# Squares and sums of some norms on VectorE, and stand-in products in more places, with new orders

## The diff under test

For the pairs 0 and 1 of norm a, the units 0 and 1 of the norms c, d and f, and the last pair of norm r, the squares and their sums are computed on VectorE, right after the centring, by one product with accumulation for each block of 64 features. ScalarE then begins at the logarithm. A second kind of stand-in, "busy" (128x128 by 128x128, into a part of a PSUM tile that is not read), may stand between the pieces of attention and experts. The counts of "idle" go from 692 to 928 in all, and 433 of "busy" are new. The orders of all four engines, and VectorE's list of small filler delays, are laid anew; the work in them is otherwise the same.

```diff
+SUMS_BY_VECTOR = {"a": (0, 2), "c": (0, 2), "d": (0, 2), "f": (0, 2), "r": (PAIRS - 1, PAIRS)}
...
+            def stand_by(_, many):
+                for _ in range(many):
+                    pe.matmul(ps_y[:, 3 * P:4 * P], still[:, 0:P], still[:, 0:P], start=False, stop=False, skip_group_check=True)
...
             def norm_root(tag, n, done, rows):
-                steps = act_root[tag]
-                act.wait_ge(*done.of(f"{tag}_cen", n))
-                for m in range(rows.start, rows.stop):
-                    last = act.activation(squared[:, m, :], cen[:, m, :], ACT.Square, accum_out=lnt[:, 1, m:m + 1])
-                last.then_inc(*steps.step("sum"))
-                act.wait_ge(*steps.of("sum", n))
+                if summed_by_vector(tag, n):
+                    act.wait_ge(*dve_sum[tag].of("sum", n))
+                else:
+                    act.wait_ge(*done.of(f"{tag}_cen", n))
+                    ...
...
             def centre(src, spare, tag, i, steps, between=None, rows=slice(0, 4)):
...
+                if summed_by_vector(tag, i):
+                    dve.wait_ge(*steps.of(f"{tag}_cen", i))
+                    for m in range(rows.start, rows.stop):
+                        last = dve.scalar_tensor_tensor(spare[:, m, :], cen[:, m, :], 1.0, cen[:, m, :], ALU.mult, ALU.mult,
+                                                        accum_out=lnt[:, 1, m:m + 1])
+                    last.then_inc(*dve_sum[tag].step("sum"))
+                    fill()
```

The end of TensorE's order, before and after (values of the last pair, then the last feed-forward layer):

```diff
-idle:1.6 ffT:2 idle:1.6 val:3.0 idle:1.92 val:3.1 v1:3 spread:0 val:3.2 val:3.3 val:3.4 val:3.5 val:3.6 val:3.7
-val:3.8 val:3.9 val:3.10 val:3.11 val:3.12 val:3.13 spread:1 val:3.14 val:3.15 val:3.16 y1T:3 yn1T:3 proj1:3 spread:2
-h3T:3 route:3 ffz0:3 spread:3 ffz1:3 ffo:3 ffT:3
+proj1:2 h3T:2 route:2 score:3.6 ffz0:2 ffz1:2 ffo:2 ffT:2 score:3.7 v1:3 spread:0 spread:1 val:3.0 idle:3.6 val:3.1
+idle:3.33 val:3.2 idle:3.7 val:3.3 idle:3.45 val:3.4 idle:3.17 val:3.5 idle:3.7 val:3.6 spread:2 idle:3.143 val:3.7
+idle:3.12 val:3.8 idle:3.7 val:3.9 idle:3.7 val:3.10 idle:3.7 val:3.11 idle:3.7 val:3.12 idle:3.7 val:3.13 idle:3.7
+val:3.14 idle:3.7 val:3.15 idle:3.7 val:3.16 idle:3.6 y1T:3 idle:3.4 yn1T:3 idle:3.6 proj1:3 idle:3.44 h3T:3 idle:3.7
+route:3 ffz0:3 ffz1:3 spread:3 ffo:3 ffT:3
```

More of the change, by code:

```diff
@@ L160 @@
 POOL_PARTS = ["rq1", "rk1", "rc1", "rq2", "rk2", "rc2"]
-ACT_ROOT = ["sum", "log", "root", "square"]
+ACT_ROOT = ["log", "root", "square"]
+SUMS_FIRST = {"a": 2, "c": 2, "d": 2, "f": 2, "r": 0}
+SUMS_BY_VECTOR = {"a": (0, 2), "c": (0, 2), "d": (0, 2), "f": (0, 2), "r": (PAIRS - 1, PAIRS)}
 ROOTS = "abcdfgr"
@@ L245 @@
-val:3.8 val:3.9 val:3.10 val:3.11 val:3.12 val:3.13 spread:1 val:3.14 val:3.15 val:3.16 y1T:3 yn1T:3 proj1:3 spread:2
-h3T:3 route:3 ffz0:3 spread:3 ffz1:3 ffo:3 ffT:3
+tok:0.0 idle:3.8 tok:0.1 idle:3.11 tok:0.2 idle:3.16 tok:0.3 tok:0.4 wc:0.0 idle:3.5 tok:0.5 idle:3.51 tok:0.12
+idle:3.6 tok:0.13 v0:0 idle:3.5 tok:1.0 idle:3.8 tok:1.1 wc:0.1 idle:3.13 tok:1.2 idle:3.16 tok:1.3 idle:3.11 tok:1.4
+rows:0.0 rows:0.1 idle:3.1 tok:1.5 rows:0.2 idle:3.2 a:0.0 rows:0.3 rows:0.4 a:0.1 rows:0.5 rows:0.6 a:0.2 a:0.3 a:0.4
@@ new lines @@
+rows:0.7 a:0.5 tok:1.12 a:0.6 a:0.7 tok:1.13 a:0.8 tok:2.0 a:0.9 tok:2.1 a:0.10 y0T:0 a:0.11 yn0T:0 a:0.12 tok:2.2
+proj0:0 a:0.13 a:0.14 a:0.15 tok:2.3 hn1T:0 gate:0 tok:2.4 gT:0 a:0.16 a:0.17 x:0.0 x:0.1 y0T:1 tok:2.5 yn0T:1 x:0.2
+x:0.3 proj0:1 x:0.4 x:0.5 x:0.6 x:0.7 busy:0.8 hn1T:1 x:0.8 x:0.9 rows:1.0 gate:1 busy:0.23 x:0.10 busy:0.3 rows:1.1
+tok:2.12 x:0.11 rows:1.2 x:0.12 x:0.13 x:0.14 x:0.15 rows:1.3 gT:1 busy:0.10 x:0.17 x:1.0 x:1.1 moeT:0 rows:1.4 x:1.2
+x:1.3 x:1.4 x:1.5 busy:0.1 x:1.6 busy:0.3 rows:1.5 busy:0.1 x:1.7 rows:1.6 x:1.8 x:1.9 busy:0.7 hn2T:0 rows:1.7 x:1.10
@@ new lines @@
+qk1:0 v0:1 x:1.11 x:1.12 tok:2.13 x:1.13 x:1.14 busy:0.1 x:1.15 busy:0.9 a:1.0 a:1.1 busy:0.11 x:1.17 fheads:0 a:1.2
+moeT:1 busy:0.1 score:0.0 a:1.3 score:0.1 a:1.4 busy:0.3 a:1.5 score:0.2 busy:0.2 a:1.6 busy:0.4 hn2T:1 a:1.7 a:1.8
+busy:0.1 a:1.9 qk1:1 busy:0.18 a:1.10 a:1.11 busy:0.3 a:1.12 score:0.3 busy:0.8 a:1.13 a:1.14 a:1.15 busy:0.11
+fheads:1 a:1.16 a:1.17 idle:3.5 score:0.4 idle:3.11 score:0.5 idle:3.17 score:0.6 idle:3.11 score:0.7 idle:3.11 y0T:2
+idle:3.7 rows:2.0 idle:3.4 yn0T:2 rows:2.1 idle:3.1 proj0:2 rows:2.2 rows:2.3 idle:3.7 rows:2.4 idle:3.24 hn1T:2
@@ new lines @@
+idle:3.6 gate:2 rows:2.5 idle:3.17 rows:2.6 idle:3.6 rows:2.7 idle:3.23 gT:2 idle:3.6 tok:3.0 x:2.0 x:2.1 v0:2 x:2.2
+tok:3.1 x:2.3 x:2.4 tok:3.2 x:2.5 x:2.6 tok:3.3 val:0.0 x:2.7 x:2.8 tok:3.4 x:2.9 tok:3.5 x:2.10 x:2.11 x:2.12 x:2.13
+x:2.14 x:2.15 val:0.1 busy:0.12 tok:3.12 a:2.0 tok:3.13 a:2.1 x:2.17 v1:0 a:2.2 moeT:2 val:0.2 a:2.3 a:2.4 a:2.5
+val:0.3 busy:0.16 val:0.4 busy:0.14 val:0.5 a:2.6 a:2.7 val:0.6 busy:0.3 hn2T:2 a:2.8 a:2.9 qk1:2 a:2.10 a:2.11
+val:0.7 a:2.12 busy:0.10 val:0.8 busy:0.16 val:0.9 a:2.13 a:2.14 busy:0.10 a:2.15 a:2.16 val:0.10 a:2.17 idle:3.9
@@ new lines @@
+heads:1 val:0.11 y0T:3 score:1.0 score:1.1 yn0T:3 proj0:3 score:1.2 val:0.12 rows:3.0 val:0.13 score:1.3 rows:3.1
+val:0.14 rows:3.2 score:1.4 hn1T:3 score:1.5 score:1.6 score:1.7 gate:3 val:0.15 rows:3.3 val:0.16 rows:3.4 rows:3.5
+y1T:0 yn1T:0 gT:3 rows:3.6 proj1:0 rows:3.7 x:3.0 x:3.1 v0:3 x:3.2 h3T:0 x:3.3 route:0 x:3.4 x:3.5 x:3.6 ffz0:0
+busy:0.5 x:3.7 x:3.8 ffz1:0 x:3.9 busy:0.11 x:3.10 x:3.11 ffo:0 x:3.12 busy:0.43 ffT:0 v1:1 x:3.13 x:3.14 busy:0.9
+val:1.0 busy:0.4 x:3.15 a:3.0 a:3.1 busy:0.1 x:3.17 moeT:3 a:3.2 a:3.3 val:1.1 a:3.4 busy:0.26 val:1.2 a:3.5 a:3.6
@@ new lines @@
+busy:0.15 a:3.7 hn2T:3 a:3.8 val:1.3 qk1:3 val:1.4 a:3.9 val:1.5 a:3.10 val:1.6 a:3.11 a:3.12 busy:0.5 val:1.7 a:3.13
+busy:0.11 a:3.14 a:3.15 busy:0.1 a:3.16 busy:0.13 a:3.17 heads:2 y0T:4 val:1.8 score:2.0 yn0T:4 score:2.1 val:1.9
+proj0:4 score:2.2 score:2.3 val:1.10 val:1.11 val:1.12 hn1T:4 score:2.4 gate:4 val:1.13 val:1.14 val:1.15 score:2.5
+gT:4 score:2.6 val:1.16 score:2.7 y1T:1 yn1T:1 x:4.0 x:4.1 proj1:1 x:4.2 x:4.3 busy:0.4 x:4.4 x:4.5 h3T:1 x:4.6
+route:1 busy:0.1 x:4.7 x:4.8 ffz0:1 busy:0.16 ffz1:1 x:4.9 ffo:1 x:4.10 busy:0.31 ffT:1 x:4.11 x:4.12 v1:2 x:4.13
@@ new lines @@
+val:2.0 x:4.14 x:4.15 val:2.1 busy:0.14 val:2.2 busy:0.14 val:2.3 x:4.17 moeT:4 idle:3.91 val:2.4 hn2T:4 idle:3.6
+qk1:4 val:2.5 idle:3.86 val:2.6 idle:3.7 val:2.7 idle:3.18 val:2.8 idle:3.9 heads:3 score:3.0 val:2.9 score:3.1
+val:2.10 val:2.11 val:2.12 score:3.2 val:2.13 score:3.3 val:2.14 val:2.15 val:2.16 y1T:2 score:3.4 yn1T:2 score:3.5
+proj1:2 h3T:2 route:2 score:3.6 ffz0:2 ffz1:2 ffo:2 ffT:2 score:3.7 v1:3 spread:0 spread:1 val:3.0 idle:3.6 val:3.1
+idle:3.33 val:3.2 idle:3.7 val:3.3 idle:3.45 val:3.4 idle:3.17 val:3.5 idle:3.7 val:3.6 spread:2 idle:3.143 val:3.7
@@ L247 @@
+idle:3.12 val:3.8 idle:3.7 val:3.9 idle:3.7 val:3.10 idle:3.7 val:3.11 idle:3.7 val:3.12 idle:3.7 val:3.13 idle:3.7
+val:3.14 idle:3.7 val:3.15 idle:3.7 val:3.16 idle:3.6 y1T:3 idle:3.4 yn1T:3 idle:3.6 proj1:3 idle:3.44 h3T:3 idle:3.7
+route:3 ffz0:3 ffz1:3 spread:3 ffo:3 ffT:3
 """
 ACT_ORDER = """
-tok:0.0 tok:0.1 tok:0.2 tok:0.3 tok:0.4 tok:0.5 ra:0 tok:0.12 tok:0.13 wc:0.0 rb:0 keys0:0.0 tok:1.0 keys0:0.1 tok:1.1
-v0:0 tok:1.2 keys0:0.2 rows:0.0 tok:1.3 wc:0.1 rows:0.2 rows:0.4 tok:1.4 a:0.0 a:0.1 rows:0.6 tok:1.5 a:0.2 a:0.3 ra:1
@@ L252 @@
[L252 to L275, removed]
-exps:2.5 un:2.2 x:4.14 x:4.15 un:2.3 gelu0:1 gelu1:1 moec:4 exps:2.6 ffo:1 rd:4 ffT:1 rf:4 val:2.0 val:2.1 val:2.2
@@ L277 @@
-hn2T:4 hs:4 val:2.3 rg:4 un:2.4 un:2.5 val:2.4 val:2.5 parts1:3.0 parts1:3.1 exps:2.7 parts1:3.2 val:2.6 heads:3
-val:2.7 score:3.0 un:2.6 exps:3.0 val:2.8 score:3.1 val:2.9 exps:3.1 un:2.7 val:2.10 val:2.11 score:3.2 score:3.3
-val:2.12 val:2.13 exps:3.2 val:2.14 val:2.15 y1T:2 score:3.4 score:3.5 yn1T:2 score:3.6 rr:2 h3T:2 route:2 gelu0:2
-exps:3.3 exps:3.4 un:3.0 exps:3.5 gelu1:2 score:3.7 ffo:2 ffT:2 un:3.1 un:3.2 un:3.3 val:3.0 v1:3 exps:3.6 exps:3.7
-un:3.4 val:3.1 val:3.2 val:3.3 un:3.5 val:3.4 val:3.5 val:3.6 val:3.7 val:3.8 val:3.9 val:3.10 un:3.6 val:3.11
@@ L282 @@
-val:3.12 val:3.13 un:3.7 val:3.14 val:3.15 y1T:3 yn1T:3 rr:3 h3T:3 route:3 gelu0:3 gelu1:3 ffo:3
+tok:0.0 tok:0.1 tok:0.2 tok:0.3 tok:0.4 tok:0.5 ra:0 tok:0.12 tok:0.13 v0:0 wc:0.0 tok:1.0 rb:0 tok:1.1 tok:1.2
+keys0:0.0 tok:1.3 keys0:0.1 keys0:0.2 wc:0.1 tok:1.4 rows:0.0 rows:0.2 a:0.0 rows:0.4 tok:1.5 a:0.1 a:0.2 ra:1 a:0.3
+a:0.4 a:0.5 rows:0.6 tok:1.12 a:0.6 a:0.7 tok:1.13 a:0.8 tok:2.0 rb:1 y0T:0 a:0.9 a:0.10 tok:2.1 a:0.11 yn0T:0 a:0.12
+tok:2.2 a:0.13 rc:0 hn1T:0 tok:2.3 gexp:0 a:0.14 a:0.15 parts:1.0 gT:0 tok:2.4 y0T:1 x:0.0 x:0.1 parts:1.1 x:0.2
@@ new lines @@
+yn0T:1 x:0.3 x:0.4 x:0.5 rc:1 x:0.6 tok:2.5 x:0.7 parts:1.2 hn1T:1 ra:2 x:0.8 rows:1.0 x:0.9 x:0.10 rows:1.1 gexp:1
+x:0.11 x:0.12 x:0.13 rows:1.2 x:0.14 x:0.15 gT:1 rows:1.3 moec:0 x:1.0 x:1.1 x:1.2 x:1.3 rd:0 x:1.4 rows:1.4 x:1.5
+x:1.6 rows:1.5 x:1.7 rf:0 rows:1.6 x:1.8 x:1.9 hn2T:0 rows:1.7 x:1.10 hs:0 tok:2.12 v0:1 x:1.11 rg:0 x:1.12 x:1.13
```

(29 more changed lines are left out.)

50 lines of the change are left out of this document (29 added, 21 removed), and 12 rows, old and new, of the table FILLS.

## The computation

```python
h = tok(x)                        # tanh layers, then a convolution of stride 2
h = h + attn0(layernorm(h))       # norm "a"; 32 heads of size 2, causal
h = h + moe0(layernorm(h))        # norm "c"; 16 experts, top 2, own norm "d"
h = h + attn1(layernorm(h))       # norm "f"; 8 heads of size 8,
                                  #   each query keeps its top 30% of the keys
h = h + ffn1(layernorm(h))        # norm "r"; half of the tokens get a gelu layer

def _layernorm(x, axis=-1, eps=1e-05):
    m = jnp.mean(x, axis=axis, keepdims=True)
    v = jnp.var(x, axis=axis, keepdims=True)
    return (x - m) / jnp.sqrt(v + eps)
```

## The kernel as it stood

| quantity | value |
|---|---|
| median time of three runs | 663.12 us |
| profiled execution, its time | 658.39 us |
| its span, slowest core | 656.9 us |
| TensorE busy | 533.5 us, 81% |
| VectorE busy | 516.4 us, 79% |
| ScalarE busy | 433.5 us, 66% |
| GpSimd busy | 162.6 us, 25% |
| mean granted TensorE clock of the cores | 0.817 to 0.837 |
| stand-in product L1164 | 285 ns mean, 108.8 us in all |
| chain that ended last | PE 35%, DVE 27%, issue 22%, ACT 12% |

### Its profile

The page is one execution under the profiler, slowest core; times in us unless marked ns, Lnnn a source line. Parts: engine busy times, 40 slices in busy tenths (PEclk is TensorE's granted clock), DMA queues, the critical chain, the costliest instruction groups (busy, mean ns, idle before and its releaser), DMA issues.

```text
span 656.9 us, 16434 instructions; the slowest of 8 cores (648.2 to 656.9 us)
## 1 busy us (share of the span) xinstructions
PE 533.5 (81%) x4563; PEld 339.1 (52%) x4563; DVE 516.4 (79%) x2506; ACT 433.5 (66%) x1196; POOL 162.6 (25%) x196
## 2 busy tenths in 40 slices
...
## 3 DMA queue, kind: packets, MB, share of 16 engines
...
...
## 4 chain that ended last, share of the span: by engine, by line
PE 35%; DVE 27%; issue 22%; ACT 12%; POOL 1%; DMA 1%; DVEq 1%; ACTq 0%; SPq 0%; POOLq 0%
DVE w_s L2038 10%; DVE m L2033 7%; PE ps_s L1164 5%; PE ps_s L763 3%; PE ps_vx L1077 3%; PE ps_y L791 2%; PE ps_s L880 2%; PE ps_s L772 2%; DVE m L2021 2%; PE ps_u L1063 2%; ACT pt L1452 1%; ACT squared L1512 1%; PE ps_y L897 1%; PE ps_vx L686 1%; PE ps_u L1065 1%
## 5 line engine op out<-in xcount | busy, mean ns | idle before, releaser
L2038 DVE MATCH_REPLACE8 w_s<-m,w_s 128x188 f32<-128x188 f32 x672 | 219.9, 334 | 0.0
L2033 DVE MAX8 m<-w_s 128x8 f32<-128x188 f32 x576 | 168.3, 338 | 0.7 <-issue 0.5
L1164 PE MATMUL ps_s<-still 128*128 128x256 bf16 x854 | 108.8, 285 | 0.4 <-ACT w_s L1422 0.4
L1164 PEld LDWEIGHTS ps_s<-still 128*128 128x128 bf16 x854 | 86.0, 103 | 17.6 <-issue 4.1
L1614 POOL TENSOR_TENSOR hp<-hrg 128x376 f32<-128x376 f32 (+1 forms) x80 | 65.5, 830 | 113.7 <-ACT hrg L1354 99.6
L1619 POOL TENSOR_TENSOR e_s<-e_s,w_s 128x564 f32<-128x564 f32 x31 | 42.7, 1381 | 131.3 <-ACT w_s L1444 109.4
L880 PE MATMUL ps_s<-hn1T,pack_up 128*128 128x376 f32 (+1 forms) x160 | 63.2, 483 | 5.2 <-ACT hrg L1354 5.1
L1316 ACT ACTIVATE e<-ps_s 128x752 f32<-128x752 f32 x64 | 51.3, 801 | 10.9 <-PE ps_y L795 9.4
L1452 ACT COPY pt<-ps_u 128x380 f32<-128x380 f32 x64 | 30.0, 468 | 42.6 <-PE ps_u L1065 42.3
L1352 ACT ACTIVATE hrg<-ps_s,pack_down 128x376 f32<-128x376 f32 (+1 forms) x80 | 41.3, 517 | 18.9 <-PE ps_s L881 18.3
L1077 PE MATMUL ps_vx<-pt,vp 128*32 128x188 f32 (+2 forms) x384 | 38.7, 357 | 17.2 <-ACT pt L1452 17.1
...
## 6 DMA issues: line engine op xcount, KB each, us to landing
...
hsum<-in_rows SPq DMA_DIRECT2D x1, 2.5 KB
```

The lines of the kernel that those rows point to most:

```text
L1164: pe.matmul(bank(b)[:, 0:STAND_IN], still[:, 0:P], still[:], start=True, stop=True)
L2033: dve.max(m8[:, k, t, :], w_s[:, k, t, :]).then_inc(*dve_t.step(f"k{k}r{r}m{t}"))
L2038: dve.match_replace(w_s[:, k, t, :], m8[:, k, t, :], w_s[:, k, t, :], NEG)\
```

## Timing with the edit

The edit saved 5.7% of the run time.

The kernel with the change takes 623.1 us, the median of four runs from 621.75 to 625.88 us; the kernel before has a median of 661.7 us over its four runs. The ratio is 0.9429 with a 95% interval from 0.9376 to 0.9482.

What follows compares the result with a forecast made beforehand. The prediction took VectorE's selection to bound the kernel from about 160 to 625 us. From 663 us it took off 6 (clock at the end), 3 (clock near 100 us) and 2 (ScalarE's relief), giving 652 us, range 638 to 666 us.

Steps and rivals of the forecast that it cites:

- A full clock near 100 us: Near 100 us TensorE is busy 10.00 of 10 us at clock 0.55; full clock gives up to 4.5, taken 3 us.
- VectorE's selection bounds the kernel from about 160 us on: From about 160 to 625 us VectorE is the limit, busy 9.68 of 10 us at 300; more stand-ins there count nothing.
- new orders are a spread of 8 us about zero: New engine orders may close or open gaps in VectorE's work: 8 us either way, nothing in the sum.
- The clock does nothing where VectorE really is full: From 300 to 310 us stand-ins raise TensorE's 0.50 clock, but TensorE does not end last, so no gain is counted.
- Full clock at the end: From 630 us on, stand-ins lift TensorE's clock from 0.50; up to 8.3 us gained, 6 us taken for overruns.
- The halving of 16.5 us: TensorE's 16.5 us busy from 630 us on, nearly all on the chain, would lose half at full clock, 8.3 us.
- The squares' own path: Norm squares moved to VectorE, at most 0.29 us a block; four took ScalarE 1.07 us; gain about nothing.
- ScalarE's relief: 24 blocks of 0.27 us, 6.4 us, leave ScalarE, mostly before 160 us; counted as 2 us gained.
- The strongest way to slower: Clock stays low, a fifth of 67 us of added "idle" delays ready products: 676 us; slower by over 1% had 0.16.

## Afterwards

### Why the prediction was wrong

The main cause of the result, shown: VectorE's selection of the largest scores, the longest work of one engine, gets its scores sooner. The largest single part of that, 17.6 of the 38.6 us, is the work of 433 stand-in products beside attention and experts, in TensorE orders laid out for them. They hold the granted clock from 120 to 160 us at 1.00, where the same orders without them had 0.67. In the medians of the cores the selection starts at 136.5 us in place of 154.6 us, takes 451.0 us from its first to its last piece in place of 463.6 us, and the end behind it takes 28.6 us in place of 34.3 us. By 320 us VectorE has done 239.6 us of work in place of 205.1 us; from 320 to 560 us it is busy 237.0 and 236.9 us.

The parts, put together one by one: the new orders, fillers and counts of "idle" alone took 645.6 us, 13.3 us less than the kernel before beside them (selection from 148.7 us, 463.2 us long, end 28.8 us). With the 433 stand-ins added it was 626.9 us (143.1, 452.0, 28.8 us), and with the squares on VectorE as well, timed beside slightly slower runs of the kernel before, 623.1 us (136.5, 451.0, 28.6 us). Taken out of the full kernel alone, the stand-ins cost 17.6 us (640.7 us). Put into the old order, the same stand-ins made the kernel slower, 667.6 us against 659.7 us, and the selection 473.3 us long. So the stretch of the selection got shorter only with new orders and stand-ins together.

Point by point:

- A full clock near 100 us was to give 3 us, the only gain counted for stand-ins ahead of the end. This is the term that was mis-sized: the stand-ins bring 17.6 us, 13.0 us of them by the first 128, in about the first 180 us. It was read from one slice of 10 us at 0.55 in the old order. The stretch that mattered was 120 to 160 us, and the old trace could not show it: its clock there was 0.93 in the median, the new orders with their counts of "idle" lowered it to 0.67 or 0.68, and the stand-ins raised it to 1.00. In the old order the same stand-ins raised the clock from 100 to 110 us from 0.67 to 0.84 in the median, and the selection started no earlier (155.7 us). In one execution of the kernel without them a core at 0.96 from 120 to 160 us ended at 623.1 us and a core at 0.59 at 639.2 us. Three products of an attention piece took 2.26 us at half clock and 1.20 us at full clock. The page "TensorE: Matmul & The Clock Gate" of the Trainium skill, section "What's actually happening", says that "the default state is throttled, and activity releases the throttle"; the traces agree in direction, with 0.67 without the stand-ins and 1.00 with them, but the profile's busy share is no measure of it: a TensorE busy 20.00 of 20 us ran at 0.50.
- VectorE's selection bounds the kernel from about 160 us on, so stand-ins there count for nothing and new orders are a spread of 8 us about zero: this is the step that failed in kind. It rested on one slice at 9.68 of 10 us, while VectorE idled 17.45 us from 280 to 320 us on the slowest core, 12.3 us in the median, and most of the time up to 160 us (busy 64.6 of 160 us in the median of the cores). The 305 stand-ins behind the first 180 us or so brought 4.6 us of the 17.6 us; without them VectorE did 114.2 us of work from 200 to 320 us, with them 117.1 us. The orders closed the hole whatever the clock: from 280 to 320 us VectorE was busy 36.2 us of 40 with the new orders alone at a clock of 0.63, 27.7 us in the kernel before at 0.67, and 24.6 us with the stand-ins in the old order at 0.72. But closing it did not pay by itself: VectorE did less from 160 to 200 us instead (31.6 us for 36.4 us), and the selection took as long as before. The orders were priced as a term of their own; alone they gave 13.3 us with the end's stand-ins in it, and with the 433 stand-ins 31.9 us, where those in the old order cost 7.9 us.
- The clock does nothing where VectorE really is full. Right where it was tested: with the stand-ins at the end taken out the clock from 560 to 600 us was 0.50, VectorE was still busy 39.26 of 40 us on the slowest core, and the selection took 451.5 us as against 451.0 us. From 320 to 400 us the clock was 0.99 before and 0.87 after, and VectorE was busy 79.0 and 78.7 of 80 us.
- Full clock at the end gives 6 us. Right in size: the time from the last selection to the end fell from 34.3 to 28.6 us, and is 33.2 us without the stand-ins there, so 4.6 us are theirs. The halving of 16.5 us did not come whole; the last part of the chain there now runs over VectorE's ranking of tokens.
- The squares' own path gains nothing, ScalarE's relief 2 us. The direction was right and the size low. With the squares back on ScalarE the kernel took 626.9 us, 3.8 us more, which is near the uncertainty of that comparison; with the 433 stand-ins out as well it was 4.9 us, beyond the noise. The selection started 6.6 us later. Four blocks cost 0.68 us in the chain against 1.07 us on ScalarE, so the path itself gained a little too. The page "VectorE: DVE Perf Modes" of the Trainium skill, section "Two Vector instructions with no wait between them", says that an operation which also writes out its accumulator is two instructions; the trace shows the two rows, 217 ns and 78 ns, overlapped to 0.17 us a block.
- The strongest way to slower was 236 more "idle" products, 67 us of TensorE time, a fifth of it ahead of products that are ready: 676 us. Both numbers were misread. There are 74 more (854 and 928), and the mean of 285 ns is the time of one product from start to end, while they overlap: all 854 kept TensorE busy for 108.8 us, all 928 for 114.5 us. The slowdown did not happen in the changed kernel, but a relative of it is real: the other 433 stand-ins made the old order 1.2% slower at a clock that did not fall. VectorE waited 6.4 us for expert output from 320 to 560 us there, and 0.6 us before.

Not tried were which single move in the orders closes the hole, and the split of the 13.3 us between orders, fillers and the new counts of "idle". By the marks about 5.5 us of it are at the end, where stand-ins were added, and 5.9 us in the earlier start.
